# Moving two conversions, two copies and three visits of maxima among the 32 chunks of an attention step

### What is the reference?

```python
qkv = jnp.einsum('oc,bct->bot', w_qkv, xn) + b_qkv[None, :, None]
q, k, v = jnp.split(qkv.reshape(b * NH, 3 * ch, t), 3, axis=1)
w = jnp.einsum('bct,bcs->bts', q * scale, k * scale)
w = jax.nn.softmax(w.astype(jnp.float32), axis=-1).astype(qkv.dtype)
a = jnp.einsum('bts,bcs->bct', w, v).reshape(b, c, t)
h = jnp.einsum('oc,bct->bot', w_proj, a) + b_proj[None, :, None]
return (xf + h).reshape(b, c, *spatial)
```

### Which lines change?

The two high parts go behind the exponentials of chunks 14 and 15 (before: 15 and 16), their copies behind those of 17 and 19 (before: 17 and 18). The last three visits come one chunk earlier, at 18, 21 and 24. No instruction is added or removed; the slots derived from the last visit (`LAST_UNIT_SLOT`, 12, and `TURN_SLOT`, 14) stay the same.

```diff
-VISITS = {2: 0, 6: 1, 10: 2, 13: 3, 14: 4, 19: 5, 22: 6, 25: 7}
+VISITS = {2: 0, 6: 1, 10: 2, 13: 3, 14: 4, 18: 5, 21: 6, 24: 7}
...
-PROJ_SLOT, HI_CHUNKS, LO_SLOT = 6, (15, 16, 17, 18), 8
+PROJ_SLOT, HI_CHUNKS, LO_SLOT = 6, (14, 15, 17, 19), 8
```

### What does the profiler show before the change?

One profiled execution on the slowest core, in us unless ns is written; L12 is line 12 of the kernel. 1 busy time (PEld: TensorE's weight loads), 2 busy tenths in 40 slices (PEclk: granted clock), 3 DMA queues, 4 the chain that ended last, 5 costly groups with the idle time before them and its releaser, 6 DMA issues.

```text
span 3074.3 us, 65921 instructions
## 1 busy us (share of the span) xinstructions
PE 2927.0 (95%) x27966; PEld 1599.3 (52%) x27966; DVE 2171.7 (71%) x2692; ACT 1599.8 (52%) x2743; POOL 1790.4 (58%) x845
## 2 busy tenths in 40 slices
PE   5999999999999999999999999999999989999994
PEld 3455555565555555555555555555555553555454
DVE  5788888868777787578788886778777564424554
ACT  3566666656566666366566665666555513131241
POOL 3777777757677777377777776777777720000000
PEclk9999999999999999999999999999999999999997
DMA  3000000000000000000000000000000011000002
GB/s 124 1 1 1 1 1 1 1 1 1 1 1 1 1 1 1 1 1 1 1 1 1 1 1 1 1 1 1 17 12 3 1 20 25 3 2 12 0 1 109
DMA packets 6643, 28.04 MB, mean 9 GB/s; under 512 B 864, under 2 KB 2272, under 8 KB 4320
## 3 DMA queue, kind: packets, MB, share of 16 engines
q1 hardware_dynamic: 6368, 24.00, 2.5%
HBM read 15.61 MB, written 8.39 MB: 8 GB/s over the span
## 4 chain that ended last, share of the span: by engine, by line
PE 87%; ACT 6%; issue 3%; DVE 3%; POOL 1%; DMA 0%; SPq 0%; ACTq 0%; POOLq 0%; DVEq 0%
PE pvo L1590 27%; PE st L1580 26%; PE mx L1559 9%; PE misc L1547 3%; PE mx L1693 3%; ACT arena L631 3%; ACT arena L682 2%; PE mx L1857 1%; PE st L1693 1%; PE mx L1818 1%; PE st L1712 1%; PE mx L1712 1%; PE st L1609 1%; PE st L1780 1%; PE mx L1609 1%
## 5 line engine op out<-in xcount | busy, mean ns | idle before, releaser
L682 ACT ACTIVATE arena<-st 128x512 f32<-128x512 f32 x2048 | 1213.3, 596 | 889.3 <-PE st L1580 870.9
L600 POOL TENSOR_TENSOR arena<-arena 128x1024 f32<-128x1024 f32 x640 | 1512.0, 2363 | 88.5 <-ACT arena L682 41.7
L940 DVE TENSOR_REDUCE arena<-mx 128x1 f32<-128x1024 f32 x1024 | 1200.3, 1215 | 309.2 <-PE mx L1559 300.2
L1580 PE MATMUL st<-arena 128*64 128x512 bf16 x8192 | 1276.2, 380 | 15.1 <-ACT arena L682 14.4
L1590 PE MATMUL pvo<-arena 128*64 128x256 f32 x8192 | 1285.9, 385 | 1.5 <-ACT arena L682 1.4
L1590 PEld LDWEIGHTS pvo<-arena 128*64 128x64 f32 x8192 | 598.3, 136 | 416.8 <-issue 156.1
L1580 PEld LDWEIGHTS st<-arena 128*64 128x64 bf16 x8192 | 504.2, 110 | 379.8 <-ACT arena L682 70.5
L596 POOL TENSOR_TENSOR arena<-arena 128x1024 f32<-128x1024 f32 x64 | 151.1, 2361 | 597.2 <-ACT arena L682 597.2
L1559 PE MATMUL mx<-arena 64*64 64x512 bf16 x4096 | 323.6, 390 | 12.0 <-DVE arena L940 12.0
L618 POOL IOTA arena<- 128x256 f32 x1 | 0.3, 345 | 364.1 <-DVE X L1258 364.1
L1559 PEld LDWEIGHTS mx<-arena 64*64 64x64 bf16 x4096 | 74.8, 105 | 223.4 <-issue 135.6
(11 more groups left out here) (268 smaller groups left out, 1992.6 us busy)
## 6 DMA issues: line engine op xcount, KB each, us to landing
X<-in_x SPq DMA_DIRECT2D x8, 1024.0 KB, 12.6
out<-X SPq DMA_DIRECT2D x8, 1024.0 KB, 9.2
arena<-in_rel_table SPq DMA_DIRECT2D x8, 364.5 KB, 5.5
arena<-in_w_qkv_t SPq DMA_DIRECT2D x1, 768.0 KB, 11.8
arena<-in_w_t SPq DMA_DIRECT2D x2, 288.0 KB, 3.3
arena<-in_w_t SPq DMA_DIRECT2D x1, 384.0 KB, 3.4
arena<-in_w_t SPq DMA_DIRECT2D x2, 192.0 KB, 3.1
arena<-in_w_proj_t SPq DMA_DIRECT2D x1, 256.0 KB, 12.0
```

The source lines that it names most:

```text
L600: pool.tensor_tensor(acc_pool[:, :, :], acc_pool[:, :, :], prob[:, j % NBUF, :, :], ALU.add).then_inc(pool_sums, 1)
L682: act.activation(prob[:, j % NBUF, c % 2, :], st[:, c % 2, :], ACT.Exp, scale=SCALE0).then_inc(exp_done, 1)
L940: dve.tensor_reduce(part_max[:, u % SUBS, u // SUBS:u // SUBS + 1], mx[u % 2][:, :, :].rearrange("p r n -> p (r n)"), AX.X, ALU.max).then_ ...
L1580: last = pe.matmul(st[half * DH:(half + 1) * DH, c % 2, :], k_side[par][:, first_key:first_key + DH], q_side[:, q_block(g)], start=(k_side ...
```

### How fast was the old version?

| | before |
|---|---|
| time, median of 3 | 3078.49 us |
| profiled execution, its own time | 3076.08 us |
| its span | 3074.3 us |
| mean granted TensorE clock | 0.987 |
| PE busy (share of the span) | 2927.0 us (95%) |
| ACT busy | 1599.8 us (52%) |
| DVE busy | 2171.7 us (71%) |
| POOL busy | 1790.4 us (58%) |
| chain that ended last, PE / ACT / issue / DVE | 87% / 6% / 3% / 3% |

### What was expected?

TensorE was taken to bound the attention steps, losing 0.38 us once in each of 56 steps: 21 us, of which 20.5 were taken, so 3078.5 - 20.5 = 3058 us, range 3054 to 3068 us.

### Faster or slower?

Run time went down by 0.52%.

The changed kernel took 3061.48 us (median of 6 runs, 3060.17 to 3064.28) against 3077.52 us for the kernel before in the same runs (6 runs, 3075.95 to 3078.96). The ratio is 0.9948, 95% interval 0.9937 to 0.9959: faster by half a per cent, 16.0 us. The profiled executions span 3058.4 us after and 3074.3 us before. The granted TensorE clock is the same, 0.986 after and 0.987 before.

The account below looks back on a forecast made before the run.

Parts of the forecast that it names:

- What bounds the step: Attention steps: TensorE bounds, almost without a gap, except once a step, when scores of chunk 19 wait for exponential 17.
- exponential 17 would end some 0.7 us earlier: ScalarE in each attention step: after the change, the exponential of chunk 17 ends some 0.7 us earlier.
- The size of the stall: At scores of chunk 19: 0.19 us idle TensorE, plus first scores showing 0.62 instead of 0.43 us; 0.38 us a step.
- That all 0.38 us come back in 56 steps: Attention layer: 56 x 0.38 = 21 us saved, of which 20.5 us were taken.
- Only one high part is left to delay a plain chunk: ScalarE after the change: one high part remains behind an exponential of a chunk without a visit; no size given.
- I find no new wait: Attention steps: VectorE reaches low parts and moved visits' maxima about a microsecond earlier; visits stay three chunks apart.
- The moved visits: The visit moved to chunk 18 gives TensorE 0.7 us of other work before the scores of chunk 19.
- The way to the other side: Visits at 18 and 21 meet VectorE still busy; TensorE waits for `mx` banks each step: 3100 us; slower: 0.03.

### Why was the prediction right, and where it was off?

The kernel before took 3077.5 us beside the changed one's 3061.5. The prediction said 3058 us, in a range from 3054 to 3068; it took a gain of 20.5 us off the 3078.5 us measured earlier. The gain was 16.0 us, 4.5 less than forecast. The two times lie only 3.5 us apart because the kernel before came out 1.0 us faster in the new runs, which is luck.

**What bounds the step.** It was said that TensorE loses time once in a step, where two high parts (ScalarE's conversions to bf16) stand behind exponentials of chunks without a visit, so that the exponential of chunk 17 comes too late for the scores of chunk 19. This held, and it is the main cause of the outcome: with the first high part alone moved from behind exponential 15 to behind 14, where TensorE has a visit to do, the kernel took 3060.0 us, and a step 35.69 us instead of 36.02, the same as with the whole change. An exponential and a high part take ScalarE 1.28 us; a chunk without a visit takes TensorE 0.86 us, one with a visit 1.57 us. Two such chunks in a row make ScalarE 2 x 0.42, about 0.8 us late, by this estimate, which the two score banks could not cover; one makes it 0.4 us late, which they cover all but 0.05 us. That exponential 17 would end some 0.7 us earlier came true: it ended 4.69 us behind the start of exponential 14 before (1537.01 to 1541.70 us) and 3.99 us after (1526.28 to 1530.27 us).

**The size of the stall, 0.38 us a step.** It was taken as 0.19 us of idle TensorE and 0.19 us by which the first scores behind the gap show more than others in the chain of waits (0.62 against 0.43 us). This was right: with both high parts in chunks with a visit (13 and 14) a step took 35.64 us, 0.38 less than before, and the kernel 3057.5 us. Whoever counts idle time alone would have forecast half. But the scores behind the gap do not run slower. The timeline before, the scores of chunks 18 and 19 with the values between them:

```profile
1540.53 0.60 PE L1580 MATMUL st<-arena 128*64 128x512 bf16 x4
...
1540.96 0.60 PE L1590 MATMUL pvo<-arena 128*64 128x256 f32 x4
...
1541.75 0.62 PE L1580 MATMUL st<-arena 128*64 128x512 bf16 x4 [0.19 <-ACT arena L682]
```

From start to modelled end four score matmuls take 0.60 us in the stream and 0.62 behind the gap. In the stream the next group starts 0.43 us behind the start of one, so that its last 0.17 us are covered; ahead of the gap nothing covers them, and they count as busy. (The chain counts a piece in the stream from the end of the one before, which is why it shows 0.43 us for the same 0.60.) From start to start the loss shows whole: scores 19 came 1.22 us behind scores 18, where plain chunks are 0.86 us apart, and that makes 0.36 of the 0.38 us. The Trainium skill, "TensorE: Matmul & The Clock Gate", section "Step-by-step: what each phase is for", says that the end of one matmul in the array overlaps the start of the next, and that a matmul by itself cannot hide it. The trace agrees: groups of 0.60 us follow each other every 0.43 us, and ahead of the gap the overlap is missing.

**That all 0.38 us come back in 56 steps.** This is the step that was mis-sized, in the words "Only one high part is left to delay a plain chunk" and the sum 56 x 0.38 = 21 us, of which 20.5 were taken. The one that is left, behind exponential 15, still costs 0.05 us a step, which went only when it too stood in a chunk with a visit (35.64 us a step): 0.33 us came back, 18.5 us in 56 steps. The attention layer became 17.0 us shorter and the whole kernel 16.0 us.

**"I find no new wait."** There was one of TensorE, in a single step (head 2, second block), which took 37.02 us instead of 36.50, so that it lost 0.52 us where nearly all others won 0.33. (Both are taken from the scores of its chunk 20 to those of the next step's chunk 20.) There VectorE works on the statistics of the second image between the maxima of two visits. The timeline of that step after (start us, us, engine line op, idle before; the first row is from a window that shows one GpSimd addition alone):

```profile
731.03 2.36 POOL L600 TENSOR_TENSOR arena<-arena 128x1024 f32<-128x1024 f32 x1
...
731.42 2.00 DVE L861 COPY arena<-arena 128x2 f32<-128x2 f32 x1
...
733.45 0.17 DVE L862 COPY arena<-arena 128x2 f32<-128x2 f32 x1
...
733.66 3.49 DVE L940 TENSOR_REDUCE arena<-mx 128x1 f32<-128x1024 f32 x3
...
736.07 0.41 PE L1559 MATMUL mx<-arena 64*64 64x512 bf16 x4 [0.70 <-DVE arena L940]
```

L861 and L862 are copies of two numbers a partition, L940 the maxima of a visit, L1559 a visit's matmuls. The copy L861 lasts 2.00 us, the maxima behind it start late, and the visit of chunk 24 waits 0.70 us for a bank. With the visits left in their old places and the high parts moved as in the change, this step took 36.43 us, 0.07 less than before, and the copy 1.15 us. No run changed the copy's length alone, so how much of the wait is the copy's and how much the moved visits' is not shown. The 0.85 us of this step and the 0.05 us of each of the 56 (2.8 us) are most of the difference between 21 and 17 us; the last 1.1 us of the 17.0 went in the preparation (0.3) and in the later layers (0.8), which the change does not reach.

**The moved visits.** The prediction counted them as cover for scores 19. They were not needed: with the high parts and copies moved and the visits left at 19, 22 and 25 the kernel took 3060.7 us, no different from the whole change. Moved alone they are worse than nothing: 3085.9 us, 36.15 us a step. The wait for the exponential then stands at the scores of chunks 20 and 21, where before the visit of chunk 19 had given ScalarE time.

**The way to the other side** that was named, visits that meet VectorE at the low parts, does exist, but only where the high parts stay late: in the kernel with the visits moved alone the maxima of the visit of chunk 18 started only behind the low parts (VectorE's leftovers of the conversion), and the visit of chunk 21 took 0.78 instead of 0.63 us. With the high parts moved as well, VectorE ends the low parts 0.34 us behind the start of that visit (1530.72 against 1530.38 us), not 1.58 us (1548.63 against 1547.05), and the visit of chunk 21 takes 0.63 us.

### What carries over to other kernels?

Small work on an engine that feeds the bottleneck is to be placed by the length of the bottleneck's slot, not by the engine's mean load: ScalarE was busy 52% of the span and still held TensorE up once in each of 56 steps, in two short slots that follow each other. A stall costs TensorE more than the idle time that the trace shows, 0.38 against 0.19 us here; it is read from start to start of like groups of matmuls, behind a gap and in a stream (1.22 against 0.86 us). With the visits moved alone TensorE's idle time in the attention layer fell from 24.4 to 18.8 us while the kernel became slower. Of a change with two edits each should be timed alone: one of the six numbers gave the gain here, and the visits, moved by themselves, cost 9 us.

### What was not expected of the hardware?

VectorE's copy L861, 128 x 2 f32 within SBUF, took 0.89 us before (737.45 to 738.34 us), 2.00 us after (731.42 to 733.42) and 1.15 us with the high parts moved alone (733.72 to 734.87), while another copy of that shape right behind it took 0.17 us. In each of these three traces a GpSimd addition of 2.36 or 2.37 us was running when the copy began (started at 735.96, 731.03 and 732.48 us), and the copy ended within 0.03 us of that addition's end (738.32, 733.39, 734.85). So it lasted until GpSimd was done, and its time went by how the two happened to meet. When the short copy began, no addition was running: before, it began at 738.38 us, behind the end of the one and 0.02 us ahead of the start of the next (738.40). The copy L861 occurs once more, in the preparation; there it took 2.27 us before and 2.16 after, and ended 0.02 us behind the end of a GpSimd memset of 3.51 us (28.90 and 28.88, 28.88 and 28.86). The Trainium skill, "SBUF — State Buffer", section "Who interferes with whom", says that VectorE's copies may need a port pair that it shares with GpSimd, and that the one that comes second is blocked for the whole instruction of the other. These ends agree with that; no run here took the GpSimd addition away to show it.
